# Row maxima of the first attention unit from fp32 strips, projected apart

### What is the reference?

```python
# L0_tok: x1 = first 512 normed rows, x2 = the next (then the last) 512
q = x1 @ Wq.T + bq
k = x2 @ Wk.T + bk
v = x2 @ Wv.T + bv
dots = jnp.einsum('bhid,bhjd->bhij', q, k) * scale      # scale = 64 ** -0.5, 512 x 512 per head
attn = jax.nn.softmax(dots, axis=-1)
out = jnp.einsum('bhij,bhjd->bhid', attn, v)
...
# L1_attn
qkv = (x @ w_qkv.T).reshape(B, N, 3, H, d).transpose(2, 0, 3, 1, 4)
attn = jnp.einsum('bhnd,bhmd->bhnm', q, k) * scale
attn = attn - diag_mask
attn = jax.nn.softmax(attn / temperature[0], axis=-1)
out = jnp.einsum('bhnm,bhmd->bhnd', attn, v)
```

### What was edited?

Small weight tiles `strip_w` are made at the start, in which head h's 8 columns stand at column 32 h. A new piece, `strips`, projects lane 0's queries and keys in fp32 through them, so that head h of the first four lies on partitions 32 h to 32 h + 7, and ScalarE evicts both. The maxima of unit 0 are taken from fp32 products of these strips and no longer wait for `arranged`; the wait moves to `shift` of unit 0. `keep_on` before the first scores goes from 32 to 8 matmuls in `tok` and from 24 to 6 in `l1`. In `tok` the constants of VectorE go ahead of the first `v`, three of their memsets move to GpSimd or fall away, and lane 1's pieces start at step 7 instead of step 5. Four small loads bring the biases to their strips.

```diff
--- before.py
+++ after.py
@@ -425,6 +425,11 @@
         power = sb("power", [NST, NST])
         power_t = sb("power_t", [NST, NST])
         prod = sb("prod", [P, 1024])
+        strip_w = sb("strip_w", [P, 2, P])
+        strip_b = sb("strip_b", [P, 2])
+        strip_bq = sb("strip_bq", [P, 1])
+        strip_k = sb("strip_k", [P, 512])
+        strip_q = prod[:, 0:512]
         mask_t = lanes[0].own[:, :, :, :].rearrange("p g t c -> p (g t c)")[:, 0:LOADED - KEPT]
         red = sb("red", [P, 2, 64])
         bias_t = lanes[1].own[:, :, :, :].rearrange("p g t c -> p (g t c)")[0:64, 0:192]
@@ -438,8 +443,10 @@
         doubled = semaphore("doubled")
         DOUBLES = 16 * (len(DOUBLED) + 2)
         weights = semaphore("weights")
+        strips_biased = semaphore("strips_biased")
         set_v = signal("set_v")
         set_a = signal("set_a")
+        set_p = signal("set_p")
         skew_done = semaphore("skew_done")
 
         x_loaded = [semaphore(f"x_loaded{n}") for n in range(LANES)]
@@ -517,11 +524,14 @@
         CAUSAL = [(n, it) for n in range(LANES) for it in reversed(range(NT))]
 
         PIECES = {
-            "tok": [("qk", 0), ("v", 1), ("qk", 1), ("v", 2)],
-            "l1": [("qk", 0), ("v", 0), ("own", 0)],
+            "tok": [("qk", 0), ("strips", 0), ("v", 1), ("qk", 1), ("v", 2)],
+            "l1": [("qk", 0), ("strips", 0), ("v", 0), ("own", 0)],
         }
 
-        LATER = {"tok": [("turn", 0), ("turn", 1), ("turn", 2)] + PIECES["tok"], "l1": PIECES["l1"]}
+        LATER = {"tok": [("turn", 0), ("turn", 1), ("turn", 2)], "l1": []}
+        for st in LATER:
+            LATER[st] += [what for what in PIECES[st] if what[0] != "strips"]
+        LATER_STEP = {"tok": 7, "l1": 0}
 
         POWER_STEP = 9
 
@@ -565,7 +575,7 @@
 
             units = len(ATT[st])
             for step in range(4 * units + 8):
-                k = step - (5 if st == "tok" else 0)
+                k = step - LATER_STEP[st]
                 if "h" in do and 0 <= k < len(LATER[st]):
                     do["h"](lanes[1], LATER[st][k])
                 if st == "tok" and "p" in do and step >= POWER_STEP:
@@ -585,7 +595,7 @@
         AT_START, BEFORE_QUERIES = 36, 4
         BEFORE_TURN = {("sparse", 0): 33, ("ffn0", 0): 10, ("l1", 0): 14, ("ffn1", 0): 22, ("l2", 0): 14, ("l2", 1): 2,
                        ("causal", 0): 18, ("causal", 1): 15, ("ffn2", 0): 17, ("l3", 0): 14, ("l3", 1): 2, ("ffn3", 0): 14, ("ffn3", 1): 3}
-        BEFORE_SCORES = {"tok": 32, "l1": 24}
+        BEFORE_SCORES = {"tok": 8, "l1": 6}
         IN_UNIT = {"tok": 5, "l1": 7, "causal": 5}
         BEFORE_MAXIMA = {("tok", 0): 8, ("l1", 0): 10}
 
@@ -679,6 +689,17 @@
                         mm = tokens_by(pe, ps[:, 512 * j + 64 * t:512 * j + 64 * t + 64], L.xt[0], t, SW(w), j)
                 mm.then_inc(*pair.fill(st, L.n, "own"))
 
+            def strips_projected(st, L):
+
+
+                if st == "tok":
+                    pe.wait_ge(*set_a.at("strips"))
+                ps = pair.take(pe, st, L.n, "strips")
+                s = 0 if st == "tok" else 1
+                pe.matmul(ps[:, 0:512], strip_w[0:64, s, :], L.xt[0][0:64, :], start=True, stop=True)
+                pe.matmul(ps[:, 512:1024], strip_w[64:128, s, :], L.xt[1 - s][64:128, :], start=True, stop=True)\
+                    .then_inc(*pair.fill(st, L.n, "strips"))
+
             def piece(st, L, what):
 
 
@@ -687,6 +708,8 @@
                 if what[0] == "own":
                     wait_xt(st, L.n, 0)
                     return own_scores(st, L)
+                if what[0] == "strips":
+                    return strips_projected(st, L)
                 if what[0] == "v":
                     src = what[1]
                     wait_xt(st, L.n, src)
@@ -718,10 +741,17 @@
 
                         if st != "tok" and i == 0:
                             keep_on(heads_t, BEFORE_SCORES.get(st, 0))
-                        pe.wait_ge(arranged[n][0], ARRANGED[st, 0] * 16 * 4)
+                        if i == 0:
+                            pe.wait_ge(*pair.read(st, n, "strips"))
+                        else:
+                            pe.wait_ge(arranged[n][0], ARRANGED[st, 0] * 16 * 4)
                         if src == 1:
                             pe.wait_ge(arranged[n][1], ARRANGED[st, 1] * 16 * 2)
                     ps = pair.take_one(pe, st, i, "m", it, h)
+                    if i == 0:
+                        pe.matmul(ps, strip_q[strip(h), it * P:(it + 1) * P], strip_k[strip(h), :], start=True, stop=True)\
+                            .then_inc(*pair.fill(st, i, "m", it, h))
+                        return
                     pe.matmul(ps, query(i, h, False)[:, it * P:(it + 1) * P], key(i, h), start=True, stop=True)\
                         .then_inc(*pair.fill(st, i, "m", it, h))
 
@@ -1240,6 +1270,7 @@
 
                 act.wait_ge(loaded, LOADS)
                 act.wait_ge(*set_v.at("all"))
+                act.wait_ge(*set_p.at("cleared"))
                 act.wait_ge(*set_a.at("b"))
                 copy(power[:, :], W("a_A", NST))
                 copy(power_t[:, :], W("a_AT", NST))
@@ -1286,7 +1317,20 @@
                     i = act.activation(L.x[:, t, :], L.x[:, t, :], ACT.Identity, bias=L.stat[:, 1, t:t + 1], scale=L.stat[:, 3, t:t + 1])
                 i.then_inc(*x_scaled.inc(L.n))
 
+            def fill_strips():
+
+
+                act.wait_ge(weights, 16)
+                act.wait_ge(*set_v.at("strips"))
+                for s, st in enumerate(("t", "l1")):
+                    for j, k in enumerate("qk"):
+                        to = strip_w[strip64(j), s, :].rearrange("p (h c) -> p h c", h=4)[:, :, 0:HD]
+                        i = copy(to, SW(f"{st}_{k}", 0, 32)[strip64(j)].rearrange("p (h c) -> p h c", h=4))
+                act.wait_ge(strips_biased, 4 * 16)
+                finish(act, act.activation(strip_bq[:, :], strip_b[:, 0:1], ACT.Copy, scale=0.125), set_a, "strips")
+
             set_up()
+            fill_strips()
             act.wait_ge(*set_v.at("bias"))
 
             def features(st, L, srcs=1):
@@ -1404,6 +1448,12 @@
 
                 if what[0] == "turn":
                     feature_rows(st, L, what[1])
+                if what[0] == "strips":
+                    act.wait_ge(*pair.filled(st, L.n, "strips"))
+                    ps = pair.view(st, L.n, "strips")
+                    q_bias, k_bias, scale = (strip_bq[:, 0:1], strip_b[:, 1:2], 0.125) if st == "tok" else (0.0, 0.0, l1_qscale[:, 0:1])
+                    act.activation(strip_q, ps[:, 0:512], ACT.Identity, bias=q_bias, scale=scale).then_inc(*pair.free(st, L.n, "strips"))
+                    act.activation(strip_k[:, :], ps[:, 512:1024], ACT.Identity, bias=k_bias).then_inc(*pair.free(st, L.n, "strips"))
                 if what[0] != "qk":
                     return
                 s = what[1]
@@ -1723,6 +1773,10 @@
             rstd("tok", lanes[0], 0, 0, 8)
             rstd("tok", lanes[0], 1, 8, 12)
             next(first_tiles)
+            pool.memset(kern[:, :], 0.0)
+            for L in lanes:
+                i = pool.memset(L.gp[:, :, :], 0.0)
+            finish(pool, i, set_p, "cleared")
             layernorm_rstd(lanes[1])
             pool.wait_ge(early, 16)
             layernorm_affine(lanes[1])
@@ -1748,6 +1802,10 @@
             sp.dma_start(lanes[0].x, clip_in[0]).then_inc(x_loaded[0], 16)
             sp.dma_start(whole[:, 0:EARLY], wwhole[:, 0:EARLY]).then_inc(early, 16)
             sp.dma_start(w_two[:, :], wsplit[:, 0:WIDE_N]).then_inc(weights, 16)
+            sp.wait_ge(*set_v.at("strips"))
+            at = WHOLE_AT["t_bqk"][0]
+            for h in range(4):
+                sp.dma_start(strip_b[32 * h:32 * h + HD, :], wwhole[HD * h:HD * h + HD, at:at + 2]).then_inc(strips_biased, 16)
             sp.dma_start(lanes[1].x, clip_in[1]).then_inc(x_loaded[1], 16)
             sp.dma_start(whole[:, EARLY:KEPT], wwhole[:, EARLY:KEPT]).then_inc(loaded, 16)
             sp.dma_start(mask_t, wwhole[:, KEPT:LOADED]).then_inc(loaded, 16)
@@ -1859,6 +1917,8 @@
             start(dve.memset(zeros_t[:, :], 0.0))
             start(dve.memset(heads_t[:, :], 0.0), "zeros")
             start(dve.memset(minus_half[:, :], -0.5), "half")
+            start(dve.memset(strip_b[:, :], 0.0))
+            start(dve.memset(strip_w[:, :, :].rearrange("p s c -> p (s c)"), 0.0), "strips")
             start(dve.memset(mc_t[:, :, :, :, :].rearrange("p b t m c -> p (b t m c)"), 0.0))
 
             def set_up():
@@ -1868,7 +1928,6 @@
                 dve.wait_ge(loaded, LOADS)
                 start(dve.tensor_reduce(sel8s[:, :], W("ident").rearrange("p (j k e) -> p e j k", j=4, k=4)[:, :, :, 0:3], AX.XY, ALU.add))
                 start(dve.tensor_reduce(sel16s[:, :], W("ident").rearrange("p (j k e) -> p e j k", j=2, k=4)[:, :, :, 0:3], AX.XY, ALU.add), "sel")
-                start(dve.memset(kern[:, :], 0.0))
                 for i in (
```

(15 more changed lines are left out.)

### What does the profiler show before the change?

One profiled execution on the slowest core, in us unless ns is written; L12 is line 12 of the kernel. 1 busy time (PEld: TensorE's weight loads), 2 busy tenths in 40 slices (PEclk: granted clock), 3 DMA queues, 4 the chain that ended last, 5 costly groups with the idle time before them and its releaser, 6 DMA issues.

```text
span 622.3 us, 8611 instructions; the slowest of 8 cores (614.0 to 622.3 us)
## 1 busy us (share of the span) xinstructions
PE 527.3 (85%) x3026; PEld 214.1 (34%) x3026; DVE 426.8 (69%) x1193; ACT 275.3 (44%) x627; POOL 67.8 (11%) x68
## 2 busy tenths in 40 slices
PE   8788898997978988985899789976678899898994
PEld 3322222222534443243222242423555432454221
DVE  7499799991887854275999195555655886655555
ACT  1646588777104304320376725340653432525430
POOL 4160000000170130050000010201001000100001
PEclk9969799999999996795799989989879799986887
DMA  7532728610000000026000000000000000000000
GB/s 229 147 93 55 218 50 98 128 22 2 1 0 1 1 2 1 0 52 152 1 1 0 2 2 0 2 0 1 1 2 2 0 1 0 2 1 0 2 0 17
DMA packets 21622, 19.97 MB, mean 32 GB/s; under 512 B 8747, under 2 KB 20779, under 8 KB 21195
## 3 DMA queue, kind: packets, MB, share of 16 engines
q1 hardware_dynamic: 21579, 19.42, 14.1%
HBM read 12.90 MB, written 6.51 MB: 31 GB/s over the span
## 4 chain that ended last, share of the span: by engine, by line
PE 46%; DVE 33%; ACT 11%; issue 5%; DMA 3%; POOL 1%; SPq 1%; DVEq 0%; ACTq 0%; POOLq 0%
DVE neg_t L1990 12%; PE pair L496 9%; PE heads_bank L756 4%; PE pair L613 3%; ACT prob_t L1317 3%; PE heads_bank L1078 2%; PE pair L510 2%; PE heads_bank L1082 2%; PE pair L988 2%; PE heads_bank L1200 2%; ACT prob_t L1371 2%; PE heads_bank L1105 2%; PE pair L943 2%; DMA arena<-spread_rows 2%; PE pair L639 1%
## 5 line engine op out<-in xcount | busy, mean ns | idle before, releaser
L1990 DVE TENSOR_REDUCE neg_t<-pair 128x1 f32<-128x512 f32 x163 | 103.9, 683 | 10.8 <-PE pair L725 9.4
L1317 ACT ACTIVATE prob_t<-pair 128x512 f32<-128x512 f32 x164 | 89.7, 609 | 33.3 <-PE pair L744 32.1
L1628 POOL TENSOR_TENSOR stat<-stat,minus_half 128x4 f32<-128x4 f32 (+1 forms) x24 | 27.4, 1142 | 495.4 <-DVE stat L1914 424.1
L613 PE MATMUL pair<-zeros_t 128*128 128x512 bf16 x290 | 70.8, 394 | 0.4 <-DVE neg_t L1990 0.4
L496 PE MATMUL pair<-xt,w_parts 64*128 64x512 f32 (+2 forms) x204 | 64.3, 749 | 5.0 <-ACT arena L1496 2.5
L2145 DVE TENSOR_TENSOR arena<-arena,pair 128x1024 f32<-128x1024 f32 (+1 forms) x38 | 44.6, 1190 | 30.9 <-PE pair L988 30.5
L725 PE MATMUL pair<-arena 64*128 64x512 bf16 x163 | 55.7, 429 | 7.5 <-DMA arena<-spread_rows 4.9
L744 PE MATMUL pair<-q_t,arena 64*128 64x512 bf16 x164 | 51.5, 392 | 6.6 <-DVE neg_t L1990 3.6
L756 PE MATMUL heads_bank<-prob_t,arena 128*9 128x512 f32 x384 | 53.1, 626 | 3.7 <-ACT prob_t L1317 3.7
L1230 ACT ACTIVATE xt<-pair 128x256 f32<-128x256 f32 x20 | 7.7, 384 | 86.7 <-PE pair L639 86.6
L613 PEld LDWEIGHTS pair<-zeros_t 128*128 128x128 bf16 x290 | 27.3, 100 | 35.1 <-issue 7.1
(11 more groups left out here) (389 smaller groups left out, 879.2 us busy)
## 6 DMA issues: line engine op xcount, KB each, us to landing
arena<-spread_rows SPq DMA_DIRECT2D x20, 192.0 KB, 3.9
skew<-kern SPq DMA_DIRECT2D x1, 2264.0 KB, 26.4
w_parts<-in_split SPq DMA_DIRECT2D x2, 1024.0 KB, 7.7
whole<-in_whole SPq DMA_DIRECT2D x1, 1866.5 KB, 11.2
spread_rows<-ahead SPq DMA_DIRECT2D x14, 128.0 KB, 2.5
scan_t<-skew SPq DMA_DIRECT2D x1, 1224.0 KB, 7.3
spread_rows<-ahead SPq DMA_DIRECT2D x6, 192.0 KB, 3.0
w_parts<-in_split SPq DMA_DIRECT2D x1, 960.0 KB, 9.4
```

The costliest lines, as they stand in the source:

```text
L613: pe.matmul(bank[:, 0:512], zeros_t[:, 0:P], zeros_t[:, :], start=True, stop=True)
L1317: act.activation(pb, pair.view_one(st, i, "e", jt, h), ACT.Exp).then_inc(*pair.free(st, i, "e", jt, h))
L1628: finish(pool, pool.tensor_tensor(L.stat[:, 3, a:b], L.stat[:, 2, a:b], minus_half[:, a:b], ALU.pow), rstd_ready, st, L.n, tag)
L1990: dve.tensor_reduce(neg_t[:, b, it, h:h + 1], ps, AX.X, ALU.max, negate=True).then_inc(*pair.free(st, i, "m", it, h))
```

### How long did it take before?

| | |
|---|---|
| time, median of 3 runs | 621.9 us |
| the profiled execution's own time | 624.11 us |
| its span on the slowest core (7) | 622.3 us |
| spans of the 8 cores | 614.0 to 622.3 us |
| granted TensorE clock, mean of the cores | 0.904 to 0.928 |
| PE / DVE / ACT / POOL busy | 527.3 / 426.8 / 275.3 / 67.8 us |
| chain that ended last, by engine | PE 46%, DVE 33%, ACT 11%, issue 5%, DMA 3% |

### Faster or slower?

The edit hardly moved the run time (-0.36%).

The changed kernel takes 619.4 us (median of 20 runs, 618.41 to 627.48) against 621.82 us for the kernel before: a ratio of 0.9964, 95% interval 0.9955 to 0.9972. That is 2.4 us of gain where 10 were forecast, and the time lies above the stated range (606.5 to 618).

What follows compares the result with a forecast made beforehand. The prediction took VectorE to set the pace in both attentions, after idle waits for the parts from DRAM on the chain of waits. It summed 5.3 + 5.8 - 1 = 10 us, so 611.8 us, range 606.5 to 618.

Steps and rivals of the forecast that it cites:

- 1 us of friction: Allowance of 1 us for lane 1's pieces starting two steps later, the added 1.1 us projections and lane 1's later LayerNorm.
- The first term: First attention, unit 0: VectorE's first reduction can start near 25.6 us instead of 30.94, a gain of 5.3 us.
- The fourth attention: Fourth attention, first unit: VectorE is free at 280.4 us but reduces at 286.26; removing this wait gains 5.8 us.
- The two terms: Gains from earlier first maxima on VectorE: 5.3 us in the first attention and 5.8 us in the fourth.
- The price of the fp32 strips: On TensorE four fp32 scores on 32-row strips take 1.14 us together, 0.29 us each, under VectorE's 0.6 us.
- the strongest case against: Strips don't overlap: 16 take 17 us against 9.7, 7.4 us more per unit, ending near 626 us; no separate chance.
- The later start of lane 1: Lane 1's pieces start two steps later, but its scores come only at step 16; covered within the 1 us allowance.

### Why was the prediction wrong?

- **The main cause.** The prediction summed 5.3 us for the first attention, 5.8 for the fourth and took off 1 us of friction. The first term failed: the first attention's part alone gave nothing (623.0 us, ratio to the kernel before 1.0019, 0.9995 to 1.0042). The maxima did start 5 us earlier there (25.90 us in place of 30.94), but this brought the four small VectorE operations that split them in three bf16 parts from 40.6 us to 35.6, into GpSimd's two long operations on the other clip (1.80 and 3.41 us from 35.55 on). They then took 1.83, 3.44, 0.99 and 0.23 us in place of 0.20, 0.18, 0.70 and 0.23, and the next step of the unit, the addition of the maxima to the queries, started at 43.42 us in place of 43.30 (in the median of the cores at 43.2 in place of 44.3). With GpSimd's two operations made to wait for the four, these took 0.8 us in all, the addition started at 38.1 us, and the kernel took 614.1 us in place of 619.4.
- **What holds VectorE up.** In the trace three of the held operations end within 0.1 us of a GpSimd operation, two of them casts out of SBUF and one a `tensor_tensor` with both inputs in SBUF; reductions out of PSUM ran beside the same GpSimd operations at their usual 0.6 us. The Trainium skill, "SBUF — State Buffer", section "Who interferes with whom", says that VectorE and GpSimd share one port pair which is locked for a whole instruction, that a VectorE cast can take this pair, and that a `tensor_tensor` with two SBUF inputs contends with a GpSimd operation that reads SBUF, but not with one that only writes it. The trace agrees, with these 1.83, 3.44 and 0.99 us. It agrees in the fourth operation too: with two SBUF inputs it took 0.23 us while GpSimd was in a memset, which only writes, and 3.30 us on core 1, where GpSimd was 2 us late and in its operation of 3.44 us, which reads. That it is the port, and not another thing that the two engines share, no run here separates; that GpSimd's operations are the cause is shown.
- **A second loss behind the first.** TensorE idled 5.10 us for the held maxima in place of 0.80, and in the following 8 us its granted clock was 0.50 (1.2 GHz) where it was 1.00 (2.4 GHz) in the kernel before, on the slowest core of each. All eight cores of the changed kernel had 0.50 or 0.51 there; of the kernel before this core alone had 1.00 throughout, and the seven others 0.50 to 0.85 in at least one of two stretches of 4 us. The Trainium skill, "TensorE: Matmul & The Clock Gate", section "What's actually happening", says that the half rate is the engine's idle state; the trace agrees in that the clock was 0.50 after this idle time. But it stayed at 0.50 for 8 us in which TensorE was busy for 7.42, and with GpSimd made to wait it fell for a while on two cores, on both of them with no idle time over 0.9 us in the 9 us before, so the long idle time is not shown to be the whole reason. In that kernel the stretch from unit 0's addition to unit 1's took 12.4 us on the six cores that kept 1.00 and 13.9 on the two others; the changed kernel took 14.0 (median). By that the clock's share is some 1.6 us, an estimate, and the held operations' share the 5.1 us by which the two kernels are apart at unit 0's addition.
- **The step that was missed.** The prediction went from "the reductions start earlier" to "the unit ends earlier", and gave the operations between them the time that they had at their old place. GpSimd's operations of 1.80 and 3.42 us stood in the trace before, at 35.42 to 40.72 us, just ahead of the first of the four at 40.63, and the third of the four was already stretched there by a memset, to 0.69 to 0.76 us on all eight cores, in place of 0.20 with GpSimd made to wait.
- **The fourth attention held.** VectorE's 5.84 us of idle time went, as forecast, and the stretch from the last variance operation ahead of this attention to its unit 0's addition fell from 32.5 to 27.2 us. This part alone took 617.3 us, 4.5 us under the kernel before, of 5.8 forecast. As the first attention's part alone gave nothing, the whole measured gain is the fourth attention's.
- **The two terms without the hindrance.** With GpSimd made to wait, the addition of the first attention's last unit started at 137.1 us in place of 142.5 before, and that of the fourth attention's last unit at 333.1 in place of 342.4: 5.4 and 9.3 us earlier (medians of the cores). The time of the slowest core fell by 7.7 us, to 614.1, of the 10 forecast.
- **The price of the fp32 strips held.** Four scores took 1.14 us, and the strongest case against, that they would not overlap, did not come.
- **The later start of lane 1.** For this, the added projections and the later LayerNorm of lane 1 the prediction allowed 1 us. With lane 1's pieces back at step 5 the changed kernel took 617.8 us, ratio 0.9938 (0.9910 to 0.9965), against 0.9964 (0.9955 to 0.9972): the intervals overlap, and a gain from step 5 is not shown. With GpSimd's two operations made to wait, though, step 5 costs 3.3 us (617.4 against 614.1), since TensorE then stands 4.00 us for lane 1.
- **What stays open.** Unit 0 of the first attention kept 1.1 us of its earlier start in the median and unit 1 kept 2.2 (57.3 us in place of 59.5), but unit 2 started its addition at 79.3 us in place of 79.1; what took this was not tested. From the last unit of the first attention to the start of the fourth the changed kernel took 129.5 us and the one before 128.8 (medians of eight cores, which range from 124 to 130 within one execution). This 0.7 us was not traced to a cause.

### What carries over to other kernels?

Before moving a run of operations earlier, lay the timelines of all engines over its new place, and not only the chain of waits: an operation of 0.2 us can take 3.4 there. Where VectorE works out of SBUF on the critical path, look at what GpSimd does at that moment; one wait that puts GpSimd's long work behind it turned 0.4% of gain into 1.2%. Such a wait must not come before work that the other engines need soon: in the kernel before, and in the changed one with lane 1's pieces at step 5, TensorE stood 3.9 to 4.0 us for it, and the wait cost the first 0.9% and left the second at 0.8% of gain. When one change acts in two places, build each alone: here one gave all of the gain, and the other, held up by GpSimd, none.

### What was not expected of the hardware?

Operations of VectorE on 128 x 16 elements took 1.83 and 3.44 us beside GpSimd operations of 1.80 and 3.41 us, against 0.20 and 0.18 us alone, while GpSimd's own took the same time in both kernels (1.80, and 3.42 against 3.41). A GpSimd memset of 0.95 us stretched a VectorE cast to 0.99 us, but left a `tensor_tensor` at 0.23; beside a GpSimd `tensor_tensor` the same instruction took 3.30 us on another core. A cast that started 0.04 us ahead of GpSimd's operation kept its 0.21 us.
